# A transposed copy of x as input, the first norm folded into Wq and the softmax, and query matmuls of 448 columns

## The diff under test

A transposed copy of x is a further input, xT, laid out on the host. The queries are computed from the raw xT, with the mean over channels subtracted from Wq once, at the start. The norm's other factor, times the softmax's scale, multiplies the rows of the scores inside the softmax. The loads of xT run ten sequences ahead of the step, its split eight. A query product now covers one 128-row part of the queries for a whole group of four sequences (448 columns), one group ahead, with two buffers of queries. The attention part's groups are all written out.

```diff
-        xT_hi, xT_lo = sa("xT_hi", [P, KC, GT], F32R), sa("xT_lo", [P, KC, GT], F32R)
+        xT_hi1, xT_lo1 = sa("xT_hi1", [P, KC, GT], F32R), sa("xT_lo1", [P, KC, GT], F32R)
-        qT, kT = sa("qT", [P, KC, GT]), sa("kT", [P, KC, GT])
+        qT, kT = [sa(f"qT{i}", [P, KC, GT]) for i in range(2)], sa("kT", [P, KC, GT])
-        xn1 = sa("xn1", [SEQ, TB, C])
+        xT_raw = sa("xT_raw", [P, TB, KC, SEQ])
+        mean_f = sa("mean_f", [P, P])
...
-            for g in range(PEELED):
-                body(g)
-            with eng.Fori(PEELED, NG - peeled) as g:
-                body(g)
-            for g in range(NG - peeled, NG + 2):
+            for g in range(NG + 2):
                 body(g)
... TensorE
-            def rows_across(b, j):
+            def weight_means():
+                pe.wait_ge(S["mean_step"], 1)
+                pe.wait_ge(w_loaded[1], 16)
                 for k in range(KC):
-                    mm = pe.transpose(psum[:, b, k * SEQ:(k + 1) * SEQ], xn1[:, j, k * P:(k + 1) * P], ident[0:SEQ, 0:SEQ])
-                mm.then_inc(filled[b], 1)
+                    mm = pe.matmul(bank(0), mean_f[:, :], wq_raw[:, k, :], start=(k == 0), stop=(k == KC - 1))
+                mm.then_inc(S["mean_step"], 1)
...
-                    queries(take(g, j, "q"), HALVES[j % 2], at, to)
+                if there(g, j, -TB):
+                    pe.wait_ge(S["xT_split"], TB * (g + 2))
+                    queries(take(g, j, "q"), g + 1, (j,), 0, GT)
+                if there(g, j, -2):
                     pe.wait_ge(S["ctx_split"], halves_split(g, j))
                     keys(take(g, j, "k"), HALVES[j % 2], at, to)
-                if there(g, j, -TB):
-                    pe.wait_ge(S["xn1_ready"], g * TB + j + TB + 1)
-                    rows_across(take(g, j, "xT"), j)
... ScalarE
-            def x_hi(g, j, stage, part, b):
-                wait_filled(act, g, j, stage, part)
-                act.activation(xT_hi[...], bank(b, P, GT)..., ACT.Copy)
+            def x_hi(t):
+                act.wait_ge(xT_loaded[t % TB], 16 * (t // TB + 1))
+                act.activation(xT_hi[t // TB % 2][:, :, cols], xT_raw[:, t % TB, :, :], ACT.Copy).then_inc(S["xT_hi_made"], 1)
...
-                                                          bias=minus_max[:, r, m:m + 1], scale=SCALE,
+                                                          bias=minus_max[:, r, m:m + 1], scale=rs1[:, j % 2, 1:2],
... GpSimd
-                    if before(g, NG - 1):
-                        inverse_root(mv1, rs1, j % 2, "stats1", "rstd1_made", t + TB + 1)
+                    if there(g, j, -1):
+                        scaled_root(t + 1)
... VectorE
-            def norm1(j, n):
-                dve.wait_ge(S["rstd1_made"], 2 * n)
-                dve.tensor_scalar(xn1[:, j, :], x_in[:, j, :], mv1[:, j % 2, 0:1], rs1[:, j % 2, 1:2],
-                                  ALU.subtract, ALU.mult).then_inc(S["xn1_ready"], 1)
+            def centre(half):
+                cols = slice(half * C // 2, (half + 1) * C // 2)
+                dve.wait_ge(S["mean_step"], 2)
+                dve.tensor_tensor(wq_raw[:, :, cols], wq_raw[:, :, cols], bank(0)[:, cols].unsqueeze(1).to_broadcast([P, KC, C // 2]),
+                                  ALU.subtract).then_inc(S["wq_centred"], 1)
...
-            stats1(0, 1, 1)
-            stats1(1, 2, 1)
-            norm1(0, 1)
-            norm1(1, 2)
-            for n in range(2):
-                x_lo(0, -1, "x0", n, n)
+            x_lo(0)
+            x_lo(1)
             weights_lo(0)
+            centre(0)
+            centre(1)
             weights_lo(1)
             weights_lo(2)
             mask_copies()
-            stats1(2, 3, 1)
-            stats1(3, 4, 1)
-            norm1(2, 3)
-            norm1(3, 4)
+            stats1(0)
+            x_lo(2)
+            x_lo(3)
             weights_lo(3)
-            for n in range(2, 4):
-                x_lo(0, -1, "x0", n, n)
+            for t in range(TB, 2 * TB):
+                x_lo(t)
...
+                    dve.wait_ge(S["rstd1_made"], 2 * (t + 1))
                     dve.wait_ge(S["scores_done"], t + 1)
...
-                        dve.tensor_scalar(minus_max[...], smax[...], -SCALE, None, ALU.mult).then_inc(S["max_made"], 1)
+                        dve.tensor_scalar(minus_max[...], smax[...], rs1[:, j % 2, 1:2], -1.0, ALU.mult, ALU.mult).then_inc(S["max_made"], 1)
...
-                if before(g, NG - 1):
-                    ...
-                    norm1(j, t + TB + 1)
+                if there(g, j, 1 - 2 * TB) and t:
+                    x_lo(t + 2 * TB - 1)
```

More of the change, by code:

```diff
@@ L24 @@
 TB = 4
-PEELED = 4
 GT = TB * SEQ
@@ L36 @@
 EPS = 1e-5
-MASKED = -3.0e38
+MASKED = -1.0e36
 SCALE = HD ** -0.5
@@ L50 @@
 TURNS = [((-1, stage, k), 0, bank) for stage, k, bank in
-         (("x0", 0, 5), ("x0", 1, 4), ("k0", 0, 6), ("k0", 1, 7), ("q0", 0, 5), ("q0", 1, 4), ("x0", 2, 6), ("x0", 3, 7))]
+         (("k0", 0, 6), ("k0", 1, 7), ("q0", 0, 5), ("q0", 1, 4))]
 for _j in range(TB):
@@ L58 @@
         TURNS += [((_j, "rank", 0), 2 * TB, 4)]
-    TURNS += [((_j, "q", 0), -2, 5), ((_j, "k", 0), -2, 7), ((_j, "xT", 0), -TB, 6)]
+    if _j < 2:
+        TURNS += [((_j, "q0", 2 + _j), None, 6)]
+    TURNS += [((_j, "q", 0), -TB, 5), ((_j, "k", 0), -2, 7)]
 class Turns:
@@ L68, in there @@
     def there(self, g, j, lag):
-        if not isinstance(g, int):
-            return True
-        if j < 0:
+        if j < 0 or lag is None:
             return g == 0
@@ L79, in nth, with build_program @@
     def nth(self, g, j, stage, part=0):
-        if stage not in ("x0", "q0", "k0") and j < 0:
+        if stage not in ("k0", "q0") and j < 0:
             g, j = g - 1, j + TB
         b = self.bank(stage, part)
[L84 to L87, removed]
+        return sum(len(self.of(i, b)) for i in range(g)) + self.of(g, b).index((j, stage, part)) + 1
     def bank(self, stage, part=0):
         return next(bank for key, _, bank in TURNS if key[1:] == (stage, part))
-def build_program(nc, x, ctxT, wq, wkv, wout, gates, w_experts, w_shared, out):
+def build_program(nc, x, xT, ctxT, wq, wkv, wout, gates, w_experts, w_shared, out):
     NB = x.shape[0]
@@ L208, in build_program @@
         wout_hi, wout_lo = sa("wout_hi", [P, KC, C], F32R), sa("wout_lo", [P, KC, C], F32R)
-        sa("gap_a", [P, 2128])
+        sa("gap_a", [P, 464])
         n0_hi, n0_lo = sa("n0_hi", [P, KC, ST], F32R), sa("n0_lo", [P, KC, ST], F32R)
+        xT_hi, xT_lo = [n0_hi[:, :, 0:GT], xT_hi1[:, :, :]], [n0_lo[:, :, 0:GT], xT_lo1[:, :, :]]
         fc0_first = [sa(n, [P, 2 * KC * P], F32R) for n in ("fc0_hi0", "fc0_lo0")]
@@ L296, in build_program @@
         x_loaded = [sem(f"x_loaded{j}") for j in range(TB)]
+        xT_loaded = [sem(f"xT_loaded{j}") for j in range(TB)]
         xres_loaded = [sem(f"xres_loaded{i}") for i in range(2)]
@@ L488, in wait_emptied, with groups @@
             eng.wait_ge(emptied[turns.bank(stage, part)], nth(g, j, stage, part))
-        def groups(eng, body, peeled):
-            for g in range(PEELED):
-                body(g)
-            with eng.Fori(PEELED, NG - peeled) as g:
-                body(g)
-            for g in range(NG - peeled, NG + 2):
+        def groups(body):
+            for g in range(NG + 2):
                 body(g)
@@ L528, in halves_split, with keys_ready, queries_ready @@
             return 2 * g + (2 if j < 2 else 3)
-        def front_ready(eng, g, j, stage, m):
+        def keys_ready(eng, g, j, m):
             if j == 0 and is_first(g):
-                wait_emptied(eng, 0, -1, stage + "0", m // 2)
+                wait_emptied(eng, 0, -1, "k0", m // 2)
             else:
-                wait_emptied(eng, g, j - 2 + m // 2, stage)
+                wait_emptied(eng, g, j - 2 + m // 2, "k")
+        def queries_ready(eng, g, j, m):
+            if not is_first(g):
+                wait_emptied(eng, g - 1, m, "q")
+            elif j == 0:
+                wait_emptied(eng, 0, -1, "q0", m // 2)
+            else:
+                wait_emptied(eng, 0, m // 2, "q0", 2 + m // 2)
         def before(g, n):
@@ L551, in _, with load_xT, load_x @@
         def _(sp):
[L552 to L555, removed]
-                    for n in range(2):
-                        sp.dma_start(WEIGHTS[n][1], WEIGHTS[n][0]).then_inc(w_loaded[n], 16)
+            def load_xT(t):
+                if t >= TB:
+                    sp.wait_ge(S["xT_split"], t - TB + 1)
+                sp.dma_start(xT_raw[:, t % TB, :, :], xT[t]).then_inc(xT_loaded[t % TB], 16)
+            def load_x(t):
+                if t >= TB:
+                    sp.wait_ge(S["stats1"], t - TB + 1)
+                sp.dma_start(x_in[:, t % TB, :], x_tok[:, t, :]).then_inc(x_loaded[t % TB], 16)
+            sp.dma_start(WEIGHTS[1][1], WEIGHTS[1][0]).then_inc(w_loaded[1], 16)
+            sp.dma_start(ctx_in[:, :], ctxT[0]).then_inc(S["ctx_loaded"], 16)
+            load_xT(0)
```

(154 more changed lines are left out.)

8 lines of the change are left out of this document (4 added, 4 removed).

## The program it belongs to

```python
def _layernorm(x, axis=-1, eps=1e-05):
    m = jnp.mean(x, axis=axis, keepdims=True)
    v = jnp.var(x, axis=axis, keepdims=True)
    return (x - m) / jnp.sqrt(v + eps)
...
    qp = q @ Wq.T                      # q = _layernorm(x), (32, 112, 512)
    kv = latent_kv @ Wkv_expand.T      # latent_kv = ctx_512, (32, 375, 128)
    k, v = jnp.split(kv, 2, axis=-1)
    ...
    scores = jnp.einsum('bhqd,bhkd->bhqk', qh, kh) * inv_sqrt_d   # 16 heads of 32
    scores = jnp.where(causal, scores, jnp.finfo(scores.dtype).min)
    attn = jax.nn.softmax(scores, axis=-1)
    out = jnp.einsum('bhqk,bhkd->bhqd', attn, vh)
    ...
    return out @ Wout.T
...
x = x + _L0_xattn_ref(_layernorm(x, axis=-1), ctx_512, Wq, Wkv_expand, Wout)
x = x + _L0_ffn_ref(_layernorm(x, axis=-1), ...)
```

## Where the time went without the edit

| | |
|---|---|
| time, median of 3 | 1529.56 us (1529.38 to 1530.09) |
| the profiled execution's own time, and its span | 1524.8 us, 1523.0 us |
| TensorE busy | 1492.7 us, 98% of the span |
| VectorE, ScalarE, GpSimd busy | 57%, 40%, 38% |
| stretch 160 to 240 us: TensorE, VectorE, ScalarE, GpSimd busy | 79.68, 56.75, 61.99, 39.58 of 80 us |
| stretch 240 to 320 us: the same | 79.44, 57.67, 62.37, 43.97 of 80 us |
| chain that ended last, by engine | TensorE 88%, VectorE 3%, DMA 3%, ScalarE 2% |

### One profiled run, no edit

One profiled execution on the slowest core, in us unless ns is written; L12 is line 12 of the kernel. 1 busy time (PEld: TensorE's weight loads), 2 busy tenths in 40 slices (PEclk: granted clock), 3 DMA queues, 4 the chain that ended last, 5 costly groups with the idle time before them and its releaser, 6 DMA issues.

```text
span 1523.0 us, 29819 instructions
## 1 busy us (share of the span) xinstructions
PE 1492.7 (98%) x10482; PEld 1279.4 (84%) x10482; DVE 869.7 (57%) x1490; ACT 611.8 (40%) x1836; POOL 580.9 (38%) x502
## 2 busy tenths in 40 slices
PE   6999999999999999999999999999999999999999
PEld 5788888888877899999999999887888888888887
DVE  6667677777665577877867867455223322233322
ACT  5877777777754333323333333422111111111111
POOL 3333446555553277865865965112100001000010
PEclk9999999999999999999999999999999999999999
DMA  6133354434356589877778765553303012030110
GB/s 193 56 99 99 86 106 87 87 91 99 75 128 123 104 317 340 287 245 266 274 257 275 248 217 184 203 183 103 98 27 111 28 54 70 14 111 28 58 54 28
DMA packets 98287, 209.96 MB, mean 138 GB/s; under 512 B 43184, under 2 KB 44208, under 8 KB 93456
## 3 DMA queue, kind: packets, MB, share of 16 engines
q1 hardware_dynamic: 86576, 177.37, 37.9%
q0 software_dynamic: 11616, 31.35, 7.2%
HBM read 161.52 MB, written 47.17 MB: 137 GB/s over the span
## 4 chain that ended last, share of the span: by engine, by line
PE 88%; DVE 3%; DMA 3%; ACT 2%; issue 2%; POOL 1%; SPq 0%; POOLq 0%; DVEq 0%; ACTq 0%
PE psum L802 62%; PE psum L1126 11%; PE psum L936 3%; PE psum L927 2%; PE psum L1028 2%; ACT probs L1227 2%; PE psum L955 1%; PE psum L1052 1%; PE psum L964 1%; PE psum L993 1%; PE psum L887 1%; PE psum L944 1%; DMA wj_raw<-in_w_shared 1%; PE psum L918 1%; PE psum L815 1%
## 5 line engine op out<-in xcount | busy, mean ns | idle before, releaser
L1527 POOL DMA_INDIRECT routed<-expert_out_dram,slot_b x56 | 55.6, 993 | 479.1 <-DVE slot_b L1986 289.3
L2004 DVE TENSOR_TENSOR h_s<-psum,silu_s 128x512 f32<-128x512 f32 x66 | 45.7, 692 | 299.6 <-PE psum L802 295.2
L802 PE MATMUL psum<-nT_hi,ws_hi 128*128 128x512 f32 x528 | 208.8, 396 | 2.9 <-DVE nT_lo L1927 2.6
L802 PE MATMUL psum<-nT_lo,ws_hi 128*128 128x512 f32 x528 | 208.6, 395 | 0.0
L802 PE MATMUL psum<-nT_hi,ws_lo 128*128 128x512 f32 x528 | 208.6, 395 | 0.0
L1227 ACT ACTIVATE probs<-psum,minus_max 112x112 f32<-112x112 f32 x512 | 176.2, 430 | 3.4 <-DVE minus_max L1662 3.4
L1499 POOL DMA_INDIRECT xg<-normed_dram,tile_ids x63 | 149.9, 2379 | 37.5 <-DMA tile_ids<-lists_dram 18.6
L802 PE MATMUL psum<-wj_hi,gT_hi 128*128 128x352 f32 x504 | 162.8, 323 | 0.0
L802 PE MATMUL psum<-wj_hi,gT_lo 128*128 128x352 f32 x504 | 162.3, 322 | 0.0
L802 PE MATMUL psum<-wj_lo,gT_hi 128*128 128x352 f32 x504 | 161.8, 321 | 0.0
L1227 ACT ACTIVATION_READ_ACCUMULATOR probs<-psum,minus_max 112x1 f32 x512 | 145.3, 284 | 0.0
(11 more groups left out here) (244 smaller groups left out, 3585.3 us busy)
## 6 DMA issues: line engine op xcount, KB each, us to landing
wj_raw<-in_w_experts SPq DMA_DIRECT2D x35, 1408.0 KB, 6.5
wj_raw<-in_w_experts SPq DMA_DIRECT2D x35, 768.0 KB, 5.2
wj_raw<-in_w_shared SPq DMA_DIRECT2D x22, 768.0 KB, 5.3
expert_out_dram<-y_c SPq DMA_DIRECT2D x63, 256.0 KB
base<-x_dram SPq DMA_DIRECT2D x8, 1024.0 KB, 5.9
x_in<-in_x SPq DMA_DIRECT2D x32, 224.0 KB, 4.1
x_res<-in_x SPq DMA_DIRECT2D x32, 224.0 KB, 3.1
x_dram<-x SPq DMA_DIRECT2D x32, 224.0 KB, 3.8
```

The lines of the kernel that those rows point to most:

```text
L802: mm = pe.matmul(out_ap, u, v, start=(n == 0), stop=(n == last))
L1527: pool.indirect_dma_start(out=routed[:, b % 2, c, :], out_offset=None, in_=expert_out_dram, in_offset=bass.IndirectOffsetOnAxis(ap=slot_b[ ...
L2004: dve.tensor_tensor(h_s[:, :], bank(b), silu_s[:, :], ALU.mult).then_inc(emptied_b[b], 1)
```

## A guess before measuring

TensorE was taken as the limit of the attention part, busy over 99% of the stretches there. The sum was 1529.6 - 19.6 (TensorE work) + 4 (second-norm waits) + 2.5 (start) = 1516.5 us, range 1508 to 1524.

## Timing with the edit

The kernel needs nearly the same time, 0.2% less.

| | before | after |
|---|---|---|
| time, median of 20 | 1529.47 us (1526.01 to 1534.88) | 1526.94 us (1524.19 to 1529.76) |
| profiled execution, its span | 1524.8 us, 1523.0 us | 1526.51 us, 1524.7 us |
| TensorE busy, 60 to 425 us | 361.23 of 365 us | 344.85 of 365 us |
| ScalarE busy, 60 to 425 us | 285.37 of 365 us | 320.59 of 365 us |
| first scores start | 21.99 us | 24.41 us |

The ratio is 0.998, 95% interval 0.9971 to 0.999: faster by 0.2%, 2.5 us, where 13 us were forecast. Even this gain is not shown by the traces: in them step 31 starts 0.47 us later than before, with one stretch of the lower clock (1.2 GHz) ahead of it where the kernel before has two. At the same mean granted clock of 0.998 the kernel before took 1524.8 us and three runs of the kernel after 1524.19 to 1524.74 us. So it stays open how much of the 2.5 us is the change and how much the clock.

The account below looks back on a forecast made before the run.

Parts of the forecast that it names:

- should cost ScalarE nothing that shows: In the softmax on ScalarE: reading the scale from a column was claimed to add no visible time.
- the unlikely way to a loss: Exponentials grow some 0.2 us each, 16 a step; ScalarE limits at 13.6 us, kernel near 1540 us; chance of slower 0.04.
- Work taken off TensorE: Attention steps: x transposes save 0.39 us, wider query matmuls 0.31 us; 0.70 us a step, 19.6 us over 28 steps.
- Given back where TensorE waits for the second norm: Once per four-step group, a faster TensorE only waits longer; about 0.6 us in each of seven groups, 4 us lost.
- The start: Kernel start: Wq's means and subtractions and four more splits of x delay the first maximum 1 to 4 us; 2.5 us taken.

## Review

### Why the prediction was wrong

The main cause: the change makes ScalarE's exponentials read their scale from memory, one factor a row, instead of a constant in the instruction. That set them 0.421 instead of 0.329 us apart, 1.47 us more in each step, which has 16 of them, and it cost 14 to 15 us, all or nearly all that the rest of the change gains. With the constant scale put back alone (and so without the norm's factor of each row in the exponential), the changed kernel took 1509.75 us beside 1526.92 us of the kernel before, 17.2 us faster instead of 2.5; in runs at the same mean clock, 0.997, it was 12 to 14 us faster than the kernel before, at 0.998 14.3 us, and its profiled execution was 15.2 us faster than that of the changed kernel.

The failed step is the sentence of the prediction that the softmax scale from a column "should cost ScalarE nothing that shows". It put the exponential itself among the things that stay equal, and named its slowing (by an assumed 0.2 us) only as the unlikely way to a loss. The measured size, 0.092 us, is half of that and already took nearly the whole gain. The Trainium skill, ScalarE: Activation LUTs, section What ACT_TABLE_LOAD costs, states that an operand of this kind adds about 93 ns to an activation; the traces agree, with 92 ns.

A second fault lies in how that risk was weighed: by whether ScalarE would become busier than TensorE. Past the first steps it did not: in the early groups, with the slow exponentials, a step took 12.40 us without a wait. What counts is the row of operations from the exponentials over the high part of the attention output, VectorE's choice of experts and reciprocal, to GpSimd's second norm, for which TensorE's transposes wait. Over that row the chain had left TensorE already before the change, though TensorE waited at its end for only 0.4 us. 1.47 us more in it, and 0.6 us less of TensorE's work beside it, turned 0.4 us of waits into 14.4 us. With the constant scale put back they were 3.4 us. With VectorE's reciprocal moved ahead of the choice, and the exponentials as slow as before that edit, they were 0.4 us again, although then the wait for the residual sum took 6.5 us.

Point by point:

- Work taken off TensorE, forecast 0.70 us a step: right in mechanism, 13 to 23% too high. Undisturbed steps went from 13.02 to 12.40 us, 0.62 us, up to step 15, and from 12.96 to 12.39 us, 0.57 us, from there on. The transposes gave their 0.39 us. The queries gave 0.23 us instead of 0.31: the 21 matmuls of queries, keys and value product at the end of a step take 3.91 us; less 0.69 us for six of 224 columns (0.115 us each) and 0.70 us for the three of the value product, twelve of 448 columns are left with 2.52 us, 0.210 us each where I had scaled 0.203 by columns. In 28 steps that is 16.0 to 17.4 us instead of 19.6.
- Given back where TensorE waits for the second norm in the groups with a choice, once a group, forecast 4 us: the place was right, the size was not, since the chain there was taken as unchanged. TensorE waited in three steps of four, 14.4 us in all with the slow exponentials (1.6 us of it in step 3, ahead of any choice), and 3.4 us with the constant scale.
- The start, forecast 2.5 us: the first maximum came 1.97 us later and the scores of step 4 3.2 us later. But with the constant scale step 4 came at 69.34 us, 0.8 us sooner than before the change, so in the first steps too the exponentials were what cost. Leaving out the column means of Wq and their subtraction brought the first scores 2.1 us earlier and did not shorten the whole measurably (1526.63 us).
- The way to a loss, ScalarE as the limit at 13.6 us a step: it did not come about. ScalarE had 10.1 us of work in a step before (61.99 of 80 us), not the 10.4 that were taken, and 1.47 us more make 11.6 us, less than TensorE's 12.4. But the kernel before with nothing changed except a scale read from memory was 18.8 us slower, so the loss lay near all the same, by waits and not by ScalarE's load.

With the constant scale the whole gain at equal clock, 12 to 14 us, is close to the 13 us that were forecast. That is partly luck: the saving was put 2 to 4 us too high, and the start, forecast as a loss of 2.5 us, gave 0.8 us.

What stays open: in the kernel before, the same slow exponential cost 18.8 us by the medians and 13 to 16 us at equal clock. The waits for the second norm are 10.0 us of it and the time lost by step 4 is 5.8 us (1.0 us lies in both), some of that from the clock. Whether the changes themselves draw more stretches of the lower clock was not tested.

### What to carry to other kernels

A change that folds a factor into an existing instruction is not free because the instruction is already there: a constant turned into an operand in memory cost 0.092 us on each of 512 short instructions. Price every instruction whose form changes, on the engines that look idle as well, and ask for each whether it stands in the chain that ended last anywhere in the loop: there the idle share of the engine says nothing. When the busiest engine gets a shorter step, take the one place where the chain had already left it and count what else the change puts into that row.

### What the hardware showed beyond that

- The extra time of a scale from memory did not depend on which tile held it or which kernel ran: 0.421 us apart with row factors rewritten in each step, and 0.421 us with a constant column written once.
- The granted clock fell to 1.2 GHz for single stretches of 3.4 us in the middle of dense work, at other places in each kernel's trace. In the kernel before one fell into step 26, which lasted 16.56 us where the same step of other groups took 13.82: its 30 matmuls of 224 columns took 5.06 instead of 3.44 us, and a wait of 1.2 us for the residual sum made up the rest. The time of an execution went with it: of the 20 runs of the kernel after, those at a mean clock of 0.998 took 1524 to 1525 us and the one at 0.993 took 1529.76 us. A difference of 2.5 us is thus within what the clock does from run to run, and kernels are better compared in runs of the same mean clock than by medians alone.
- At the start of the kernel after, TensorE waited 1.99 us for the low part of Wq, and from 16.9 to 20.2 us the clock was at 1.2 GHz: the query matmuls there are 0.21 us apart instead of 0.11.
